# Bias seeds of PSUM moved from ScalarE to VectorE, and one gather per two blocks replaced by single-row loads

### What is the reference?

```python
h = relu(layernorm(x))
node_t = h @ W_node + b_node              # 6250 x 256
edge_t = edge_attr @ W_edge + b_edge      # 206250 x 256
messages = node_t[src] * edge_t
aggregated = segment_sum(messages, dst)
out = x + aggregated @ W_out + b_out
```

### What does the change do?

`seed` goes from ScalarE's program to VectorE's: one copy after each one-hot, one after each flush (or after the first product), each behind a wait for the product that read the bank. ScalarE's program keeps the row loads and no longer waits for each product; it waits once per block. In every even block from 2 on, the second tile is not gathered by GpSimd: its 128 rows come by single-row loads, 32 on each queue in each of the two blocks before. The first product of such a block is done in two halves. VectorE's wait for `aT_ready` goes from the eighth pair of a block to the fourteenth.

```diff
+SP_TURNS = [(20, 0)] * 2 + [(12, 8)] * 4 + [(20, 0)] * 2
+ACT_TURNS = [(5, 0)] * 2 + [(3, 2)] * 16 + [(5, 0)] * 14
...
-    SPLOAD, ACTLOAD = 32, 16
+    SPLOAD, ACTLOAD = 32, 32
+    SP3, ACT3 = 32, 32
+    SPN, ACTN = P + SP3, P + ACT3
...
+        third_rows = x_ring[:, 0, 2, :]
...
# SyncE; ScalarE's fetch_rows is changed in the same way, with act_third
+            def fetch_rows(z, turn, third):
+                first = sum(n + m for n, m in SP_TURNS[:turn])
+                for n in range(first, first + sum(SP_TURNS[turn])):
...
+                    q = sp_list[n]
+                    if q < P:
+                        sp.dma_start(row_pair[z][q:q + 1, 0, :].bitcast(U8), row_in_table(held[0][n % SPLOAD])
+                                     ).then_inc(sp_landed[z], 16)
+                    elif third:
+                        q += (0 if z else 64) - P
+                        sp.dma_start(third_rows[q:q + 1, :].bitcast(U8), row_in_table(held[0][n % SPLOAD])
+                                     ).then_inc(sp_third, 16)
...
# GpSimd
+                    if third and j == 1:
+                        continue
                     pool.indirect_dma_start(out=gathered[:, s, j, :], out_offset=None, in_=node_table,
...
# ScalarE
-            def seed(i, j):
-                m = 8 * i + j + 4
-                act.wait_ge(msg_ready, m - 3)
-                nc.scalar.copy(ps_E[j % 4][0:TE], bias2[0:TE, 1, :, :]).then_inc(seeded, 1)
...
+                if not (isinstance(b, int) and b < 2):
+                    act.wait_ge(msg_ready, 32 * b - 20)
...
                 for c in range(4):
                     for j in range(8):
-                        seed(4 * b + c, j)
-                        fetch_rows(1 - z, 32 * c + 4 * j)
+                        if (c, j) == (0, 2) and z == 0 and not (isinstance(b, int) and b == 0):
+                            act.wait_ge(msg_ready, 32 * b + 1)
+                            act.sem_inc(third_free, 1)
+                        fetch_rows(1 - z, 8 * c + j, not (isinstance(b, int) and b == NBLK - 1))
...
# VectorE
-                nc.vector.tensor_tensor(msg[:, q, :, :], ps_E[q][:], rows, ALU.mult).then_inc(msg_ready, 1)
+                if (c, u, r) == (0, 0, 0) and third_turn is not None:
+                    nc.vector.tensor_tensor(msg[:, q, 0, :], ps_E[q][:, 0, :], gathered[:, s, 2 * q, :], ALU.mult)
+                    dve.wait_ge(sp_third, 32 * SP3 * third_turn)
+                    dve.wait_ge(act_third, 32 * ACT3 * third_turn)
+                    nc.vector.tensor_tensor(msg[:, q, 1, :], ps_E[q][:, 1, :], third_rows, ALU.mult).then_inc(msg_ready, 1)
+                else:
+                    nc.vector.tensor_tensor(msg[:, q, :, :], ps_E[q][:], rows, ALU.mult).then_inc(msg_ready, 1)
+
+            def seed(q, done):
+                dve.wait_ge(msg_ready, done)
+                nc.vector.tensor_copy(ps_E[q][:], bias2[:, 1, :, :]).then_inc(seeded, 1)
...
                     for u in range(quads):
                         one_hot(i, u)
+                        if not (isinstance(i, int) and i == 0 and u == 0) and not (turns < 4 and u > 1):
+                            seed((2 * u + 3) % 4, 8 * i + 2 * u)
                         for r in range(2):
-                            multiply(b, c, u, r, row_turn)
+                            multiply(b, c, u, r, first_quads, row_turn, third_turn)
                             if r == 0 and not (isinstance(i, int) and i == 0 and u == 0):
                                 flush(*((i, u - 1) if u else (i - 1, 3)))
+                            if r == 0 and not (turns < 4 and u > 0):
...
+                                seed((2 * u) % 4, 8 * i + 2 * u + 1)
...
-                            if at == (0, 7) and done:
+                            if at == (1, 5) and done:
                                 dve.wait_ge(aT_ready, b - 1)
```

More of the change, by code:

```diff
@@ L5, with fetch_order @@
 QUAD = 4 * TE
+SP_TURNS = [(20, 0)] * 2 + [(12, 8)] * 4 + [(20, 0)] * 2
+ACT_TURNS = [(5, 0)] * 2 + [(3, 2)] * 16 + [(5, 0)] * 14
+def fetch_order(turns):
+    pair, third, order = 0, TE, []
+    for n, m in turns:
+        order += [*range(pair, pair + n), *range(third, third + m)]
+        pair, third = pair + n, third + m
+    return order
 def gnn_program(nc, x, src, src_raw, src_rows, dst, base, edge, w_node, b_node, w_edge, b_edge, w_out, b_out, out):
@@ L63, in gnn_program @@
         table_bytes = node_table.bitcast(U8).rearrange("n d -> (n d)")
-        row_at = nc.dram_tensor("row_at", (NBLK + 2, 2 * P), I32, kind="Internal").ap()
+        row_at = nc.dram_tensor("row_at", (NBLK + 2, SPN + ACTN), I32, kind="Internal").ap()
         x_ring = sb("x_ring", [P, 4, 4, D])
@@ L81, in gnn_program @@
         row_pair = [x_ring[:, 1, 1:3, :], pair_rows[:]]
-        row_calc = pair_rows[0:NBLK + 2, 0, :].bitcast(I32)
-        sp_idx = x_ring[0:1, 2, 2, :].bitcast(I32).rearrange("a (z p) -> a z p", z=2)
-        act_idx = x_ring[0:1, 1, 3, :].bitcast(I32).rearrange("a (z p) -> a z p", z=2)
+        third_rows = x_ring[:, 0, 2, :]
+        row_calc = pair_rows[0:NBLK + 2, :, :].rearrange("p t d -> p (t d)").bitcast(I32)[:, 0:SPN + ACTN]
+        sp_idx = [x_ring[0:1, 2, 2 + z, :].bitcast(I32)[:, 0:SPN] for z in range(2)]
+        act_idx = [x_ring[0:1, 1 - z, 3, :].bitcast(I32)[:, 0:ACTN] for z in range(2)]
         src_all = sb("src_all", [P, 64 * (NBLK + 1)], I32)
@@ L205, in gnn_program @@
         act_idx_seen = sem("act_idx_seen")
+        sp_third = sem("sp_third")
+        act_third = sem("act_third")
+        third_free = sem("third_free")
         raw_stats = sem("raw_stats")
@@ L308, in load_sp_indices @@
             def load_sp_indices(b, z):
-                sp.dma_start(sp_idx[:, z, :], row_at[bass.ds(b, 1), 0:P]).then_inc(sp_idx_loaded[z], 16)
+                sp.dma_start(sp_idx[z], row_at[bass.ds(b, 1), 0:SPN]).then_inc(sp_idx_loaded[z], 16)
             held = [None]
-            def fetch_rows(z, first, rows=16):
-                for n in range(first, first + rows):
+            sp_list = fetch_order(SP_TURNS)
+            def fetch_rows(z, turn, third):
+                first = sum(n + m for n, m in SP_TURNS[:turn])
+                for n in range(first, first + sum(SP_TURNS[turn])):
                     if n % SPLOAD == 0:
                         held[0] = nc.values_load_multi_w_load_instructions(
-                            sp_idx[0:1, z, n:n + SPLOAD], engines=[nc.sync.engine], min_val=0, max_val=(N - 1) * ROW,
+                            sp_idx[z][0:1, n:n + SPLOAD], engines=[nc.sync.engine], min_val=0, max_val=(N - 1) * ROW,
                             skip_runtime_bounds_check_because="src holds row numbers of x")[1]
-                    sp.dma_start(row_pair[z][n:n + 1, 0, :].bitcast(U8), row_in_table(held[0][n % SPLOAD])
-                                 ).then_inc(sp_landed[z], 16)
+                    q = sp_list[n]
[6 more added lines that the diff above has]
+                                     ).then_inc(sp_third, 16)
             def edge_block(b, z, turns):
@@ L335, in edge_block @@
                             sp.dma_start(x_res, rows_of(x, 2 * b - 4, 2)).then_inc(x_res_loaded, 16)
-                        fetch_rows(1 - z, 32 * c + 16 * s)
+                        if (c, s) == (1, 0) and z == 0 and not (static and b == 0):
+                            sp.wait_ge(msg_ready, 32 * b + 1)
+                            sp.sem_inc(third_free, 1)
+                        fetch_rows(1 - z, 2 * c + s, not (static and b == NBLK - 1))
             sp.wait_ge(row_at_stored, 16)
@@ L385, in _, with gather @@
                 pool.wait_ge(node_stored[z], 16 * stores_in(z))
-            def gather(b, c, s, tiles=TPG):
+            def gather(b, c, s, tiles=TPG, third=False):
                 i = 4 * b + c
@@ L397, in gather, with gather_block @@
                                             ).then_inc(rows_landed[s][j // 4], 16)
-            def gather_block(b):
+            def gather_block(b, third):
                 for c in range(4):
@@ L402, in gather_block @@
                     few = c == 1 and not (isinstance(b, int) and b == 0) or c == 3 and isinstance(b, int) and b < MORE
-                    gather(b, c, 0, 6 if few else 8)
+                    gather(b, c, 0, 6 if few else 8, c == 0 and third)
                     gather(b, c, 1, 6 if c == 3 else 8)
[L405 to L408, removed]
+            gather_block(0, False)
+            gather_block(1, False)
+            with pool.Fori(1, NBLK // 2) as q:
+                gather_block(2 * q, True)
+                gather_block(2 * q + 1, False)
+            gather_block(NBLK - 1, True)
             pool.wait_ge(idx_staged, IT)
@@ L508, in load_act_indices, with fetch_rows, queue_block @@
             def load_act_indices(b, z):
-                act.dma_start(act_idx[:, z, :], row_at[bass.ds(b, 1), P:2 * P]).then_inc(act_idx_loaded[z], 16)
```

(73 more changed lines are left out.)

### What did one profiled run look like?

One profiled execution on the slowest core, in us unless ns is written; L12 is line 12 of the kernel. 1 busy time (PEld: TensorE's weight loads), 2 busy tenths in 40 slices (PEclk: granted clock), 3 DMA queues, 4 the chain that ended last, 5 costly groups with the idle time before them and its releaser, 6 DMA issues.

```text
span 1975.6 us, 49110 instructions
## 1 busy us (share of the span) xinstructions
PE 1740.5 (88%) x10495; PEld 1549.1 (78%) x10495; DVE 950.9 (48%) x2123; ACT 587.6 (30%) x1035; POOL 1482.7 (75%) x1571
## 2 busy tenths in 40 slices
PE   8879888899889888898898988888988988998987
PEld 6678787788778777787787887777877877887887
DVE  6455444444544445445444444444444544444444
ACT  6523232223223223232232232232222222232231
POOL 7777777777777777777777777777777777777775
PEclk9889999998998999999999998999998999998999
DMA  9755555555555555655555555555555555565554
GB/s 307 245 167 174 168 173 175 172 165 181 174 161 177 180 163 172 183 163 173 177 160 182 173 163 176 180 164 173 174 172 172 168 178 175 161 182 171 167 172 144
DMA packets 138497, 348.71 MB, mean 177 GB/s; under 512 B 36455, under 2 KB 57529, under 8 KB 138233
## 3 DMA queue, kind: packets, MB, share of 16 engines
q0 software_dynamic: 74976, 204.83, 35.3%
q1 hardware_dynamic: 50278, 132.01, 20.5%
q10 hardware_dynamic: 12978, 9.60, 1.7%
HBM read 333.45 MB, written 12.85 MB: 175 GB/s over the span
## 4 chain that ended last, share of the span: by engine, by line
POOL 27%; issue 23%; PE 19%; DMA 14%; ACTq 6%; DVE 6%; DVEq 2%; ACT 1%; SPq 1%; POOLq 0%
POOL gathered L394 27%; DMA gathered<-node_table,src_stage 14%; PE ps_A L989 9%; PE ps_E L975 7%; ACTq L519 5%; DVE msg L734 4%; PE ps_E L949 2%; DVEq L738 1%; ACT ps_E L479 1%; PE ps_E L939 1%; ACTq L516 1%; DMA x_ring<-row_at 1%; SPq L319 0%; ACT aT_sb L501 0%; DVE aggT L743 0%
## 5 line engine op out<-in xcount | busy, mean ns | idle before, releaser
L394 POOL DMA_INDIRECT gathered<-node_table,src_stage x1504 | 1425.8, 948 | 460.8 <-issue 426.5
L989 PEld LDWEIGHTS ps_A<-sel,msg 128*128 128x128 f32 x6440 | 887.8, 203 | 314.1 <-DVE msg L734 184.6
L989 PE MATMUL ps_A<-sel,msg 128*128 128x80 f32 x6440 | 890.5, 284 | 200.0 <-DVE msg L734 199.3
L975 PE MATMUL ps_E<-we_sb,e_sb 128*128 128x256 f32 x3224 | 918.6, 410 | 19.7 <-ACT ps_E L479 11.6
L479 ACT COPY ps_E<-bias 128x512 f32<-128x512 f32 x802 | 472.2, 589 | 1234.0 <-DVE msg L734 939.8
L734 DVE TENSOR_TENSOR msg<-ps_E,gathered 128x512 f32<-128x512 f32 x752 | 515.8, 686 | 511.7 <-DMA gathered<-node_table,src_stage 456.0
L975 PEld LDWEIGHTS ps_E<-we_sb,e_sb 128*128 128x128 f32 x3224 | 590.6, 203 | 75.5 <-ACT ps_E L479 13.8
L743 DVE TENSOR_TENSOR aggT<-aggT,ps_A 128x160 f32 x403 | 129.6, 322 | 350.2 <-PE ps_A L989 276.3
L697 DVE TENSOR_TENSOR sel<-ps_I,rel 128x320 f32<-128x320 f32 x403 | 193.8, 481 | 52.4 <-issue 44.5
L381 POOL DMA_INDIRECT raw<-in_x,src_early x50 | 47.5, 949 | 15.2 <-issue 14.9
L747 DVE COPY src_stage<-src_all 128x16 int32 (+1 forms) x100 | 19.4, 194 | 73.1 <-ACT aT_sb L501 73.1
(11 more groups left out here) (84 smaller groups left out, 284.0 us busy)
## 6 DMA issues: line engine op xcount, KB each, us to landing
e_sb<-in_edge SPq DMA_DIRECT2D x202, 512.0 KB
pair_rows<-node_table ACTq DMA_DIRECT2D x1664, 1.0 KB
pair_rows<-node_table SPq DMA_DIRECT2D x1664, 1.0 KB
x_ring<-node_table SPq DMA_DIRECT2D x1536, 1.0 KB
x_ring<-node_table ACTq DMA_DIRECT2D x1536, 1.0 KB
gathered<-node_table,src_stage POOLq DMA_INDIRECT x1508, 3.3
x_ring<-in_x SPq DMA_DIRECT2D x12, 512.0 KB, 6.1
node_table<-msg SPq DMA_DIRECT2D x24, 256.0 KB, 4.8
```

The source lines that it names most:

```text
L394: pool.indirect_dma_start(out=gathered[:, s, j, :], out_offset=None, in_=node_table, in_offset=bass.IndirectOffsetOnAxis(ap=src_stage[:, c ...
L975: last = nc.tensor.matmul(ps_E[j % 4][0:TE, t, :], e_sb[:, (j // 4) % 2, c * TE:(c + 1) * TE], we_sb[:], start=False, stop=True, skip_grou ...
L989: last = nc.tensor.matmul(ps_A[u % 2][:, h, 0:WIN], msg[0:TE, j % 4, t, h * P:(h + 1) * P], sel[0:TE, u % 2, 2 * r + t, :], start=(r == 0 ...
```

### What were the times without the change?

| | before |
|---|---|
| median of runs | 1978.96 us |
| the profiled execution | 1977.4 us, span 1975.6 us |
| PE busy | 1740.5 us (88%) |
| DVE busy | 950.9 us (48%) |
| ACT busy | 587.6 us (30%) |
| POOL busy | 1482.7 us (75%) |
| chain that ended last | POOL 27%, issue 23%, PE 19%, DMA 14%, ACT's queue 6%, DVE 6% |

### What was predicted before the run?

GpSimd's issue of row gathers was taken to bound the kernel; 12 gathers fewer at 1.25 us each save 15 us, so 1979 - 15 = 1964 us, with VectorE absorbing the seeds. Predicted 1965 us, range 1959 to 1981.

### What happened to the run time?

Slower: a run takes 4.0% more time than it did.

| | before | changed |
|---|---|---|
| median of the runs | 1978.96 us | 2057.66 us (2053.63 to 2060.88) |
| ratio | | 1.0398, interval 1.0387 to 1.0410 |
| the profiled execution | 1977.4 us, span 1975.6 us | 2053.63 us, span 2051.8 us |
| PE, DVE, ACT, POOL busy | 1740.5, 950.9, 587.6, 1482.7 us | 1750.7, 1408.1, 123.0, 1470.2 us |

What follows compares the result with a forecast made beforehand.

Steps and rivals of the forecast that it cites:

- GpSimd's gathers set the pace at 1.25 us each, and 12 fewer save 15 us: On GpSimd's path, one gather fewer in each even block from 2 to 24: 12 x 1.25 = 15 us saved.
- The 64 more row loads per block cost nothing, since they go to the SyncE and ScalarE queues, "which GpSimd doesn't share": On the SyncE and ScalarE queues: 64 more row loads per block, given no price in the forecast.
- VectorE has room for the seeds, at about 0.6 us each: On VectorE: 802 seeds raise busy time from 951 to about 1430 us, about 54 us of a block, fitting in 74.
- VectorE loses the 73 us of waits for ScalarE's aT copy: On VectorE: 73 us of waits for the aT copy go, as that wait moves five to six pairs later.
- The rival named: seeds in VectorE's order overflow its slack, about 2090 us: On VectorE: 802 x 0.8 = 642 us meet 529 us of shrinkable waits, so 1979 + 113 us; slower given 0.15.

### Why was the prediction wrong?

The main cause first: the 64 added single-row loads per block made the 512 KB loads of edge features land in 9.8 us instead of 3.9. With two edge buffers, and a block of 75 us using 8 loads, a load has, by estimate, about 75 / 8 = 9.4 us from the freeing of its buffer to its first use. 3.9 us fits in that, 9.8 does not. TensorE then waits for edge loads (176 us in all, 5.5 before), VectorE's products come later, gather buffers come free later, and GpSimd, which paced the kernel before, stands idle 86 us longer. With these loads left out, and all else of the change kept, the kernel took 1965.68 us in place of 2057.66, and GpSimd's idle time was back at 461.8 us (460.8 before the change).

- **GpSimd's gathers set the pace at 1.25 us each, and 12 fewer save 15 us.** Right as a mechanism and nearly in size: with the gathers left out and the added row loads not issued, the kernel took 1965.68 us, ratio 0.9938 (0.9922 to 0.9955), 13 us below the kernel before.
- **The 64 more row loads per block cost nothing, since they go to the SyncE and ScalarE queues, "which GpSimd doesn't share".** This is the step that failed. It put their price at nothing because they left the pacing engine, and looked only at who issues them. Their price was 92 us: with the rows added and the seeds left on ScalarE the kernel took 2065.59 us, so this step alone accounts for the whole loss. The transfers meet on the way: 120 of an edge load's 128 packets started within 0.2 us of their time before while the last 8 started 3 to 6 us late, and of the 16 semaphore updates that end the load only the last was late. The Trainium skill, in "DMA: Bandwidth & Descriptors", section "Why a DMA increments its semaphore by 16 and not by 1", says that the shape of a transfer decides how many of the 16 DMA engines carry it, and that a transfer from SyncE's or ScalarE's queues that uses few takes the lowest-numbered. The trace agrees as far as it goes: a row load is one packet of 1024 bytes, exactly 8 of 128 packets are late, and 15 of 16 semaphore updates are not. The packet records don't name the engine, so that it is one DMA engine, shared with the row loads, is inferred, not shown. How much of the late landing comes from SyncE's own rows and how much from ScalarE's is open too.
- **VectorE has room for the seeds, at about 0.6 us each.** Right. The seeds moved alone gave 1980.28 us, ratio 1.0009 (0.9999 to 1.0019), and VectorE's busy time came to 1408 us where 1430 was forecast. That the 0.6 us held owes something to luck, as it was taken from ScalarE's copy: a seed's own record is 685 ns long. But records of neighbours on VectorE overlap; a seed began at 1049.11 us and the next product at 1049.70. So 802 seeds added 457 us of busy time, 0.57 us each.
- **VectorE loses the 73 us of waits for ScalarE's aT copy.** Right: that wait is no longer in the list. It was worth no time by itself: the run with the seeds moved alone had this change too, and was no faster than the kernel before.
- **The rival named: seeds in VectorE's order overflow its slack, about 2090 us.** It lies near the measured time by luck, for it has the wrong cause. With the seeds moved alone nothing was lost.

The nearest rival is that SyncE issued edge loads late. By estimate it has 160 x 0.32 + 5 x 2.1 = 62 us of row and register loads in a block, where it had 128 x 0.32 + 4 x 2.1 = 49. With its register loads cut from five a block to one it waited for TensorE about as long as before the change (399.7 against 408.5 us), and the kernel still took 2060.09 us, with edge loads landing in 11.2 us. So late issue isn't needed for the loss. Whether it would cost something with the landing put right stays open: the run with register loads in place of the added row loads kept SyncE and ScalarE busy for longer than the rows had, and took 2182.7 us for another reason, TensorE waiting for ScalarE.

### What carries over to other kernels?

That the new issuer has time doesn't make it free to move work off the pacing engine. Ask which transfers the moved ones meet on the way, and how much time the tightest of those has between the freeing of its buffer and its use. The mean share of busy DMA engines doesn't answer that; in the same 75 us it was 0.57 before and 0.58 after. The price of one-row loads isn't linear in their number either: here all of the 64 added a block cost 92 us, and half of them 10.

### What did the runs show of the hardware that was not expected?

- The landing of a 128-partition load of 512 KB rose from 3.84 to 4.58 to 9.78 us with 128, 144 and 160 one-row loads on each of two queues in a block of 75 us, and only through its last 8 packets. The mean busy share of the DMA engines stayed level: 0.57 in the kernel before, 0.58 in the same stretch of the changed kernel, which this line shows (us of PE, PEld, DVE, ACT, POOL, each with its count, then the granted clock, the DMA share and GB/s):

```profile
975.00:1050.00 75.00, 65.12 (x398) 57.62 (x396) 53.29 (x110) 2.59 (x5) 55.82 (x60) 0.95 0.58 172
```

- VectorE's float32 copy of 128x512 from SBUF to PSUM took 685 ns, as long as its product of the same shape (684 ns), and longer than ScalarE's copy (589 ns). Where another instruction followed at once, it began 0.60 us after the copy's start.
- A load of one register from SBUF took 0.27 us on SyncE (0.55 from start to start with its bounds check) and 0.30 us on VectorE, and one of 32 registers on SyncE 2.1 us, six to seven row loads' worth (0.32 us each).
